# The two factors of each head of a state-space stage added ahead of the matmul

## The edit

After the two factors of a unit are built, GpSimd adds the second to the first for heads 0 to 2 of the unit, and VectorE for heads 3 to 7, in place in `w[s][0]`. Each waits for both builders where its operands need it. TensorE waits for the two sums and multiplies once per head.

```diff
+        s_sp, s_sd = sem("a_sum_pool"), sem("a_sum_dve")
...
                 nc.gpsimd.tensor_tensor(four(w[s][1], C)[:, 0:CUT], bc(a2[:, cut, :], C, 3), bc(cim[:, cut, :], KT, 2),
                                         ALU.mult).then_inc(s_wp, 1)
+                pool.wait_ge(s_wp, u + 1)
+                nc.gpsimd.tensor_tensor(four(w[s][0], C)[:, 0:CUT], four(w[s][0], C)[:, 0:CUT], four(w[s][1], C)[:, 0:CUT],
+                                        ALU.add).then_inc(s_sp, 1)
...
                 if part == 0:
                     pe.wait_ge(s_v, u + 1)
-                    pe.wait_ge(s_wp, u + 1)
-                    pe.wait_ge(s_wd, u + 1)
+                    pe.wait_ge(s_sp, u + 1)
+                    pe.wait_ge(s_sd, u + 1)
...
-                    for k in two:
-                        last = nc.tensor.matmul(ps[part][:, h, :], v[s][:, cols], w[s][k][:, cols], start=(k == 0), stop=(k == 1))
+                    last = nc.tensor.matmul(ps[part][:, h, :], v[s][:, cols], w[s][0][:, cols], start=True, stop=True)
...
+            def sum_factors(u):
+                s = u % 2
+                dve.wait_ge(s_wp, u + 1)
+                dve.wait_ge(s_wd, u + 1)
+                tt(four(w[s][0], C)[:, CUT:UH], four(w[s][0], C)[:, CUT:UH], four(w[s][1], C)[:, CUT:UH], ALU.add).then_inc(s_sd, 1)
...
                 if each(3, k):
                     low(k - 3)
+                if each(-1, k):
+                    sum_factors(k + 1)
```

## The program it belongs to

```python
dtA = A * dt[:, None]
Cc = Bc[None, :, :] * Cc
Cc = Cc * (jnp.exp(dtA) - 1.0) / A
V = jnp.exp(dtA[:, :, None] * ell)
K = 2.0 * jnp.einsum('chn,hnl->chl', Cc, V).real
...
h = h + attention(layernorm(h))
h = h + ffn(layernorm(h))
```

## Where the time went without the edit

| what | value |
|---|---|
| time, median of 3 runs | 2004.01 us (2002.95 to 2004.88) |
| the profiled execution: its own time | 2003.63 us |
| the profiled execution: its span | 2001.8 us |
| TensorE matmul (PE) busy | 1880.9 us, 94% |
| VectorE (DVE) busy | 1116.8 us, 56% |
| ScalarE (ACT) busy | 645.5 us, 32% |
| GpSimd (POOL) busy | 622.1 us, 31% |
| window 140 to 160 us: PE, DVE, ACT, POOL busy | 17.58, 17.99, 16.75, 20.00 us of 20 |
| window 120 to 140 us: the same | 14.21, 14.72, 14.06, 10.46 us of 20 |

### One profiled run, no edit

One profiled execution on the slowest core, in us unless ns is written; L12 is line 12 of the kernel. 1 busy time (PEld: TensorE's weight loads), 2 busy tenths in 40 slices (PEclk: granted clock), 3 DMA queues, 4 the chain that ended last, 5 costly groups with the idle time before them and its releaser, 6 DMA issues.

```text
span 2001.8 us, 31132 instructions
## 1 busy us (share of the span) xinstructions
PE 1880.9 (94%) x13212; PEld 1022.1 (51%) x13212; DVE 1116.8 (56%) x1409; ACT 645.5 (32%) x975; POOL 622.1 (31%) x315
## 2 busy tenths in 40 slices
PE   0676999999999999999999999999999999999999
PEld 0576666665656565545554444444444444444444
DVE  7986577777788888746544544444444444111011
ACT  4377243334333444311123333333333334100000
POOL 6674133333343434532103232222222321111101
PEclk9988999999999999999999999999999999999999
DMA  2122211110122121254413322322322213443341
GB/s 94 32 63 77 60 54 21 45 44 22 51 77 74 60 64 51 91 201 148 146 65 117 98 95 64 106 93 65 104 69 91 95 64 102 180 145 131 116 148 43
DMA packets 99818, 173.40 MB, mean 87 GB/s; under 512 B 13984, under 2 KB 75168, under 8 KB 91744
## 3 DMA queue, kind: packets, MB, share of 16 engines
q1 hardware_dynamic: 99680, 171.41, 26.8%
HBM read 114.22 MB, written 56.11 MB: 85 GB/s over the span
## 4 chain that ended last, share of the span: by engine, by line
PE 78%; DVE 7%; POOL 2%; issue 1%; ACT 1%; DMA 0%; DVEq 0%; ACTq 0%
PE acc L1207 15%; PE acc L1281 15%; PE acc L1208 15%; PE ps_p L1011 4%; PE ps_p L1013 3%; PE ps_p L1012 3%; PE acc L1125 3%; PE acc L1126 3%; PE acc L1127 3%; PE ps_t L1038 3%; PE ps_p L1027 2%; PE ps_p L1029 2%; PE ps_p L1028 2%; PE ps_l L1223 2%; PE ps_i L1237 1%
## 5 line engine op out<-in xcount | busy, mean ns | idle before, releaser
L1207 PE MATMUL acc<-x_hi,q_f 128*128 128x512 f16 x1376 | 522.2, 380 | 0.0
L1208 PE MATMUL acc<-x_lo,q_f 128*128 128x512 f16 x1376 | 521.6, 379 | 0.0
L1281 PE MATMUL acc<-down_levels,hid_parts 128*128 128x512 f16 x1376 | 300.1, 379 | 0.0
L971 POOL TENSOR_TENSOR prob<-prob,mx 128x1024 f32<-128x1024 f32 x64 | 121.4, 1896 | 368.7 <-DVE mx L1564 368.7
L1207 PEld LDWEIGHTS acc<-x_hi,q_f 128*128 128x128 f16 x1376 | 134.5, 98 | 175.0 <-issue 17.7
L1281 PEld LDWEIGHTS acc<-down_levels,hid_parts 128*128 128x128 f16 x1376 | 133.1, 98 | 163.2 <-issue 5.0
L982 POOL TENSOR_SCALAR q_f<-q_raw 128x2048 f16<-128x2048 int32 x22 | 118.0, 5363 | 316.1 <-PE acc L1208 314.5
L1208 PEld LDWEIGHTS acc<-x_lo,q_f 128*128 128x128 f16 x1376 | 134.6, 98 | 156.9
L1011 PE MATMUL ps_p<-x_hi,w_qk 128*128 128x512 f16 x512 | 194.8, 380 | 0.0
L1013 PE MATMUL ps_p<-x_hi,w_qk 128*128 128x512 f16 x512 | 194.1, 379 | 0.0
L1012 PE MATMUL ps_p<-x_lo,w_qk 128*128 128x512 f16 x512 | 194.1, 379 | 0.0
(11 more groups left out here) (285 smaller groups left out, 3069.3 us busy)
## 6 DMA issues: line engine op xcount, KB each, us to landing
q_raw<-in_gu_q SPq DMA_DIRECT2D x22, 1024.0 KB, 7.1
hidden_parts<-hidden SPq DMA_DIRECT2D x42, 512.0 KB, 3.5
hid_parts<-hidden_parts SPq DMA_DIRECT2D x15, 1376.0 KB, 6.6
down_raw<-in_down_q SPq DMA_DIRECT2D x22, 512.0 KB, 5.3
w_raw<-in_w_qk SPq DMA_DIRECT2D x8, 1024.0 KB, 5.5
h_tokens<-n_tok SPq DMA_DIRECT2D x16, 512.0 KB, 3.7
o_parts<-ot SPq DMA_DIRECT2D x32, 256.0 KB, 2.3
wv_raw<-in_w_o SPq DMA_DIRECT2D x8, 1024.0 KB, 5.0
```

What stands on the lines that cost most here:

```text
L971: nc.gpsimd.tensor_tensor(prob[s % 2][p][:], prob[s % 2][p][:], bc(mx[p][:], H, 2), ALU.subtract).then_inc(s_sub[p], 1)
L1207: nc.tensor.matmul(acc[u % 2][:, m, :], lev, x2_hi[:, k, tok], start=(k == 0), stop=False)
L1208: last = nc.tensor.matmul(acc[u % 2][:, m, :], lev, x2_lo[:, k, tok], start=False, stop=(k == KT - 1))
L1281: last = nc.tensor.matmul(acc[n % 2][:, b, :], parts[n % 3][:, at], levels[:, i, b * CH:(b + 1) * CH], start=(i == 0 and part == 0), stop= ...
```

## On the chip

Slower: a run takes 0.84% more time than it did.

| | before | after |
|---|---|---|
| time, median of 4 runs | 2004.45 us (2002.95 to 2005.80) | 2020.88 us (2020.09 to 2021.95) |
| ratio to before, 95% interval | 1 | 1.0084 (1.0071 to 1.0097) |
| span of the profiled execution | 2001.8 us | 2020.2 us |
| TensorE matmul, VectorE, GpSimd busy | 1880.9, 1116.8, 622.1 us | 1871.5, 1142.5, 650.2 us |
| first matmul of the second stage | 201.42 us | 219.59 us |

The account below looks back on a forecast made before the run. The prediction took GpSimd, with the VectorE operations that hold it up, to bound the first stage. Additions of 25 us less 13 us of recovered waits gave +12 us: 2016 us, range 2003 to 2031 us.

Parts of the forecast that it names:

- The two additions exclude each other and GpSimd's other work, 1.6 us a regular unit: First stage: GpSimd's addition (0.83 us) and VectorE's (about 0.7 us) can't overlap; with two semaphore hops about 1.6 us a unit.
- both additions count, sixteen times over, 25 us in all: First stage: the cost of both additions falls on the path in each of sixteen units, adding 25 us.
- GpSimd, with what holds it up, is the bound: First stage, steady part: GpSimd has no idle time, about 6.3 us a unit, and VectorE operations hold it up.
- A shorter product, and a slower GpSimd that needs it later, give back about 13 us: First stage: part of GpSimd's 32.7 us of waiting for the products is recovered, about 13 us.
- The later mean delays ScalarE's squares: First stage: VectorE waits for GpSimd ahead of the mean, which delays ScalarE's squares; no separate size given.

## Looking back

### Why the direction was right, and which terms were off

The main cause: VectorE's new addition has both operands in SBUF and so takes turns with GpSimd, and VectorE is the engine that had the least time to spare. With GpSimd's addition alone the kernel took 2004.7 us; with VectorE's too, 2020.9 us, so VectorE's is worth 16.2 us. With one of its operands in PSUM, the same addition took 0.81 us and not 1.52 us, and the kernel 2008.9 us. Some 11 to 12 of the 16 us are thus the taking of turns, on both engines, and 4 to 5 the instruction itself.

Point by point:

- *Forecast 2016 us, slower; measured 2020.9 us, slower by 16.4 us where 12 were forecast.* Direction and range held, but two of the steps below did not.
- *The two additions exclude each other and GpSimd's other work, 1.6 us a regular unit.* It held for the regular units: 7.74 us from one to the next, against 6.2 us before, 1.5 us more. The addition in PSUM shows the exclusion by experiment.
- *So both additions count, sixteen times over, 25 us in all.* The sum was near, its parts weren't. Only six of the 15 intervals from unit to unit were regular, and those grew by 8.8 us together. Both together cost 20.7 us over a kernel with one matmul and no addition (2000.2 us); GpSimd's alone cost 4.5 us, VectorE's alone 17.7 us.
- *GpSimd, with what holds it up, is the bound.* This step failed beyond the regular units. GpSimd waited 32.7 us for the product before, VectorE only 14.3 us for anything, as it also does the tables, the rotations and the search for the largest weights in between. GpSimd's addition came mostly out of its spare time: with the halved product, that wait was 29.1 us with no addition and 7.3 us with this one alone. VectorE's addition, 24.3 us in sum, found 8.1 us of spare time (14.3 to 6.2 us) and left 16.2 us over, which is what it measured. That the two agree so well is partly luck, as other VectorE instructions also changed their lengths: its part of the second factor, for one, from 21.5 to 26.6 us in sum.
- *A shorter product, and a slower GpSimd that needs it later, give back about 13 us.* This is the term that was mis-sized. GpSimd's wait for the product did fall by 11.4 us (32.7 to 21.3 us), but that is not time won for the kernel: halving the product alone gave 4 us (2000.2 us), and making it whole again beside the additions cost 3 us (2023.9 us). The product's length was seldom what set the time: TensorE itself waited for VectorE.
- *The later mean delays ScalarE's squares.* Putting the mean ahead of the addition gained nothing (2021.9 us): VectorE's waits for ScalarE went, but its turns behind GpSimd got longer. What the delay costs by itself stays open.
- *Not foreseen: the clock.* With half the product, the granted clock between 60 and 200 us fell from 0.89 to 0.74. It wasn't the cause: with the additions and both matmuls it was 0.87, and the kernel was still 19.6 us slower than before. How much more the halved product would have given back at the clock of before isn't shown.

What stays open: how the 12 us divide between VectorE's own waits and those of GpSimd. The two engines' waits feed each other, and no run separates them.

### What to carry to other kernels

Before moving work to GpSimd or VectorE, look for the engine with the least idle time over the whole stage, not in one regular stretch. Here the addition on that engine cost 16 to 18 us and the other one 3 to 5 us. A relieved engine that others seldom wait for gives back little (4 us for half of all the products here). A VectorE instruction with both operands in SBUF next to a busy GpSimd can take as much longer as one GpSimd instruction lasts (2.48 us and not 0.81 us, behind one of 1.92 us), and GpSimd's next instruction waits for it in turn (2.50 us and not 1.92 us). With one operand in PSUM the addition took its own time only (0.81 us, against 1.52 us in the mean). Compare the same line's shortest and mean duration to see it, since such waiting is recorded as busy.

### What the runs showed of the hardware

A VectorE instruction of one column can wait over 1.5 us. In the kernel with the second operand of VectorE's addition in PSUM, L485 on 128x1, both operands in SBUF, took 1.69 us and ended (141.30) just behind GpSimd's L242 (141.28). Elsewhere it took as little as 0.16 us; the 16 of its kind cost 9.4 us:

```profile
138.77 2.51 POOL L242 TENSOR_TENSOR phase<-a,c_re 128x1024 f32<-128x1024 f32 x1
139.61 1.69 DVE L485 TENSOR_TENSOR n_rs<-n_mean,n_rs 128x1 f32<-128x1 f32 x1
```

The turns alternate: where both engines had the next instruction ready, the one that had waited went first, at every hand-over of one regular unit of the changed kernel (161.10 to 168.84 us of its timeline). And when work is taken from TensorE, its clock can fall: between 60 and 200 us the granted clock was 0.89 before, 0.79 with the halved product and no additions, and 0.74 in the changed kernel, and a matmul record of the product took 301, 328 and 361 ns in the mean.
